# Ranks of a router's tokens: the sums over earlier tiles taken by TensorE with ones, where GpSimd kept running sums, with a new order of stages

### What does this kernel compute?

```python
x2 = layernorm(x, ln2_g, ln2_b).reshape(B * S, H)        # 1152 x 128
C = CAP_FACTOR * (T * TOP_K // E)                        # 72 slots for each of 64 experts
probs = jax.nn.softmax(x2 @ wr, axis=-1)
gate_v, gate_i = jax.lax.top_k(probs, TOP_K)             # TOP_K = 2
ef = gate_i.reshape(-1)
oh = jax.nn.one_hot(ef, E, dtype=x2.dtype)
pos = jnp.sum((jnp.cumsum(oh, axis=0) - oh) * oh, axis=1).astype(jnp.int32)   # rank of the token at its expert
keep = (pos < C).astype(x2.dtype)
buf = jnp.zeros((E, C, H), x2.dtype).at[ef, posc].add(tok)                    # rows go to slots
h = jax.nn.gelu(jnp.einsum('ech,ehf->ecf', buf, w1) + b1[:, None, :])
y = jnp.einsum('ecf,efh->ech', h, w2) + b2[:, None, :]
ys = y[ef, posc] * (gf * keep)[:, None]
```

### Which lines change?

The tile `run`, its zeroing, its nine additions on GpSimd and the semaphore `run_ready` go away. TensorE's count for a unit now starts with one matmul with ones for each tile in front of the unit, from tile 0 on, as wide as the unit (its one-hot tile broadcast over the unit's tiles); then come the matmuls within the unit. All accumulate into one bank. The ids of all rows are copied in one GpSimd instruction near the start instead of in four. The list of stages is a new one from its first line to its last; of it the first row and the last nine rows are shown.

```diff
@@ -180,36 +180,36 @@
 
 
 ORDER_FOUND = """
-    tok_z:0 tok_shift:0 tok_z:1 tok_turn:0 tok_norm_a:0 tok_norm_b:0 tok_shift:1 tok_turn:1 tok_z:2 tok_norm_a:1
-    tok_z:0 tok_shift:0 tok_z:1 tok_turn:0 tok_norm_a:0 tok_norm_b:0 tok_shift:1 tok_turn:1 tok_z:2 tok_norm_a:1
...
-    gn_center:3 moe_qk:1 gn_var:3 moe_norm_b:2 gn_rstd:3 moe_pv:0 gn_apply:3 moe_v:1 moe_scores:1 moe_out:0
-    dif_out:3 moe_turn:2 moe_peak:1 moe_lower:1 moe_qk:2 moe_v:2 rt_norm_a:0 moe_norm_a:3 moe_scores:2 rt_norm_b:0
-    moe_pv:1 moe_peak:2 rt_turn:0 moe_norm_b:3 rt_logits:0 rt_gate:0 moe_lower:2 moe_out:1 moe_turn:3 moe_pv:2
-    moe_qk:3 rt_norm_a:1 rt_norm_b:1 moe_out:2 moe_scores:3 rt_count:0 moe_v:3 moe_peak:3 rt_send_b:0 rt_turn:1
-    rt_norm_a:2 moe_lower:3 rt_logits:1 moe_pv:3 rt_send_a:0 moe_out:3 rt_norm_b:2 rt_gate:1 rt_send_c:0 rt_norm_a:3
-    rt_turn:2 rt_logits:2 rt_count:1 rt_norm_b:3 rt_turn:3 rt_gate:2 rt_turn:4 rt_logits:3 rt_send_c:1 rt_send_a:1
-    rt_flip:0 rt_count:2 rt_logits:4 rt_turn:5 rt_flip:1 rt_gate:3 rt_gate:4 rt_send_a:2 rt_bias:0 rt_send_b:1
-    rt_count:3 rt_send_a:3 rt_logits:5 rt_flip:2 rt_send_c:2 rt_gate:5 rt_count:4 rt_send_b:2 rt_count:5 rt_send_b:3
-    rt_bias:1 rt_bias:2 rt_flip:3 rt_bias:3 rt_send_c:3
+    tok_z:0 tok_shift:0 tok_z:1 tok_turn:0 tok_norm_a:0 tok_z:2 tok_shift:1 tok_norm_b:0 tok_shift:2 tok_turn:1
...
+    gn_center:3 moe_qk:1 dif_base:3 gn_var:3 moe_norm_b:2 gn_rstd:3 moe_pv:0 moe_v:1 gn_apply:3 moe_scores:1
+    moe_turn:2 moe_out:0 rt_norm_a:0 dif_out:3 moe_peak:1 moe_qk:2 moe_lower:1 rt_norm_b:0 moe_v:2 moe_norm_a:3
+    moe_scores:2 rt_turn:0 moe_pv:1 moe_peak:2 moe_norm_b:3 rt_logits:0 moe_lower:2 moe_turn:3 moe_out:1 moe_pv:2
+    moe_qk:3 rt_norm_a:1 moe_out:2 moe_scores:3 rt_norm_a:2 moe_v:3 moe_peak:3 rt_gate:0 moe_lower:3 rt_count:0
+    rt_norm_b:1 moe_pv:3 rt_turn:1 rt_send_a:0 rt_norm_b:2 rt_logits:1 rt_send_c:0 moe_out:3 rt_send_b:0 rt_gate:1
+    rt_turn:2 rt_norm_a:3 rt_norm_b:3 rt_count:1 rt_logits:2 rt_gate:2 rt_turn:3 rt_logits:3 rt_send_c:1 rt_flip:0
+    rt_count:2 rt_turn:4 rt_gate:3 rt_flip:1 rt_turn:5 rt_logits:4 rt_logits:5 rt_send_b:1 rt_gate:4 rt_gate:5
+    rt_bias:0 rt_send_a:1 rt_send_a:2 rt_count:3 rt_send_b:2 rt_count:4 rt_flip:2 rt_send_c:2 rt_send_b:3 rt_count:5
+    rt_bias:1 rt_flip:3 rt_bias:2 rt_send_a:3 rt_bias:3 rt_send_c:3
@@ -384,7 +384,6 @@
         gate = sb("gate", [TP, NT, 4])
         oh = sb("oh", [TP, NT, 2, E])
         oh_both = sb("oh_both", [TP, NT, E], BF16)
-        run = sb("run", [TP, NB + 1, E], BF16)
         before16 = sb("before16", [TP, TP], BF16)
         ones16 = sb("ones16", [TP, TP], BF16)
         cum = sb("cum", [TP, TPB, 2, E])
@@ -404,7 +403,7 @@
             tri_made before_made z_raw z_biased tok_added h_norm var rstd_ready
             normed x_turned rot_parts q_ready k_full k_ready v_ready s_full exp_done peak_ready peak_turned lowered sums_taken ctx_scaled base_ready
             ctx_ready gn_stat gn_back gn_ready out_added affine_ready hid_ready
-            mask_ready logits_ready picked run_ready slot_ready gate_in ids_in blank_made blank_sent put_ready xe_ready h_in h_full y_full ys_ready
+            mask_ready logits_ready picked slot_ready gate_in ids_in blank_made blank_sent put_ready xe_ready h_in h_full y_full ys_ready
             x2_ready src_ready stored rope_q_ready rows_doubled rt_normed gm_ready gmT_ready bias_added lam_ready square_ready gn_mean_back gn_centred
             gn_scaled placed gate_exp dve_step pool_step final_ready
            """.split()
@@ -579,10 +578,10 @@
             st.link(pool.memset(blank[:, :, :], 0.0))
             pool.memset(blank[:, :, D:D + 1], NOWHERE).then_inc(S["blank_made"], 1)
             pool.memset(mid[:, :, :], 0.0).then_inc(S["zero_made"], 1)
-            pool.memset(run[:, 0, :], 0.0).then_inc(S["run_ready"], 1)
             st.step(pool.memset(ones16[:, :], 1.0))
             pool.wait_ge(S["const_in"], 16)
             pool.tensor_copy(before16[:, :], const("before", TP)).then_inc(S["before_made"], 1)
+            pool.tensor_copy(xrow[:, :, :, :, D].rearrange("p b n k -> p (b n k)"), const("ids", TP)).then_inc(S["ids_in"], 1)
             def rsqrt(stage, b, twice=False):
 
                 pool.wait_ge(S["var"], var_of[stage, b])
@@ -639,26 +638,11 @@
                     pool.wait_ge(S["normed"], normed_count["x2", b])
                     st.link(pool.tensor_tensor(tiles(norm, b), tiles(norm, b), row("L0_attn_g2"), ALU.mult))
                     pool.tensor_tensor(tiles(norm, b), tiles(norm, b), row("L0_attn_be2"), ALU.add).then_inc(S["x2_ready"], 1)
-                if stage == "rt_gate" and b < NB - 1:
-
-                    pool.wait_ge(S["picked"], b + 1)
-                    pool.wait_ge(S["run_ready"], b + 1)
-                    g = TPB * b
-                    st.link(pool.tensor_tensor(run[:, b + 1, :], run[:, b, :], oh_both[:, g, :], ALU.add))
-                    for i in range(1, TPB):
-                        last = pool.tensor_tensor(run[:, b + 1, :], run[:, b + 1, :], oh_both[:, g + i, :], ALU.add)
-                        if i < TPB - 1:
-                            st.link(last)
-                    last.then_inc(S["run_ready"], 1)
-                if stage == "rt_gate" and b < NB:
-
-                    t = slice(TPB * b, TPB * b + TPB)
-                    pool.tensor_copy(xrow[:, b, :, :, D], const("ids", TP).rearrange("p (n k) -> p n k", k=2)[:, t, :]).then_inc(S["ids_in"], 1)
                 if stage in SENDS:
 
                     n = SENDS.index(stage)
                     u = unit_of(b, n)
-                    pool.wait_ge(S["ids_in"], b + 1)
+                    pool.wait_ge(S["ids_in"], 1)
                     pool.wait_ge(S["rows_doubled"], u + 1)
                     if b == 0:
                         pool.wait_ge(S["blank_sent"], 16)
@@ -930,15 +914,18 @@
 
                     pe.wait_ge(S["picked"], b + 1)
                     batch, g, w = unit(b)
-                    pe.wait_ge(S["run_ready"], batch + 1)
                     job = (stage, b, 0)
                     o = fill(pe, job)
-                    for j, n in enumerate(range(g.start, g.stop)):
+                    n = g.stop - g.start
+                    for earlier in range(g.start):
+                        mm(o[0:TP, 0:E * n], ones16[:, :], oh_both[:, earlier, :].unsqueeze(1).broadcast_to([TP, n, E]),
+                           start=(earlier == 0), stop=False)
+                    for j in range(n):
                         to = o[0:TP, E * j:E * j + E]
-                        mm(to, before16[:, :], oh_both[:, n, :], start=True, stop=False)
-                        for earlier in range(TPB * batch, n):
-                            mm(to, ones16[:, :], oh_both[:, earlier, :], start=False, stop=False)
-                        last = mm(to, ones16[:, :], run[:, batch, :], start=False, stop=True)
+                        for earlier in range(g.start, g.start + j):
+                            mm(to, ones16[:, :], oh_both[:, earlier, :], start=(earlier == 0), stop=False)
+                        last = mm(to, before16[:, :], oh_both[:, g.start + j, :], start=(g.start + j == 0),
+                                  stop=(j == n - 1 or g.start == 0))
                     last.then_inc(filled(job), 1)
                 elif stage == "rt_flip":
                     job = (stage, b, 0)
```

More of the change, by code:

```diff
@@ L203 @@
-    moe_norm_b:1 moe_scores:0 dif_pv2:3 moe_peak:0 dif_out:2 moe_turn:1 moe_lower:0 moe_v:0 gn_sum:3 moe_norm_a:2
-    gn_center:3 moe_qk:1 gn_var:3 moe_norm_b:2 gn_rstd:3 moe_pv:0 gn_apply:3 moe_v:1 moe_scores:1 moe_out:0
-    dif_out:3 moe_turn:2 moe_peak:1 moe_lower:1 moe_qk:2 moe_v:2 rt_norm_a:0 moe_norm_a:3 moe_scores:2 rt_norm_b:0
-    moe_pv:1 moe_peak:2 rt_turn:0 moe_norm_b:3 rt_logits:0 rt_gate:0 moe_lower:2 moe_out:1 moe_turn:3 moe_pv:2
-    moe_qk:3 rt_norm_a:1 rt_norm_b:1 moe_out:2 moe_scores:3 rt_count:0 moe_v:3 moe_peak:3 rt_send_b:0 rt_turn:1
@@ new lines @@
+    tok_z:3 tok_turn:2 src_norm_a:0 src_norm_b:0 tok_norm_a:1 tok_norm_a:2 src_turn:0 tok_norm_b:1 tok_norm_b:2
+    tok_shift:3 tok_turn:3 rope_qk:0 src_norm_a:1 src_norm_a:2 tok_norm_a:3 src_norm_b:1 rope_v:0 rope_scores:0
+    rope_peak:0 src_turn:1 src_norm_b:2 tok_norm_b:3 rope_lower:0 src_turn:2 rope_qk:1 rope_pv:0 rope_qk:2
+    rope_scores:1 rope_out:0 rope_v:1 src_norm_a:3 rope_peak:1 rope_lower:1 src_norm_b:3 x1_norm_a:0 x1_norm_b:0
+    rope_v:2 rope_pv:1 rope_scores:2 x1_affine:0 x1_turn:0 rope_out:1 net_in:0 rope_peak:2 src_turn:3 x1_norm_a:1
@@ new lines @@
+    rope_lower:2 rope_qk:3 x1_norm_b:1 rope_pv:2 x1_affine:1 net_out:0 x2_norm_a:0 x1_turn:1 rope_out:2 rope_v:3
+    rope_scores:3 rope_peak:3 x2_norm_b:0 rope_lower:3 net_in:1 x1_norm_a:2 mix_norm_a:0 x1_norm_b:2 rope_pv:3
+    net_out:1 rope_out:3 x1_turn:2 x1_affine:2 mix_norm_b:0 net_in:2 x2_norm_a:1 x1_norm_a:3 net_out:2 x2_norm_b:1
```

(12 more changed lines are left out.)

### What did one profiled run look like?

How to read it: one execution, slowest core, us unless ns; L and a number is a source line. 1 busy time by engine, 2 the same in 40 slices (tenths; PEclk the granted TensorE clock), 3 DMA queues, 4 the chain that set the end, 5 groups by cost and what they waited for, 6 DMA issues and landing times.

```text
span 408.2 us, 13028 instructions
## 1 busy us (share of the span) xinstructions
PE 333.0 (82%) x5298; PEld 287.2 (70%) x5298; DVE 211.0 (52%) x624; ACT 199.1 (49%) x556; POOL 193.8 (47%) x315
## 2 busy tenths in 40 slices
PE   8777989988668798798988866339999999999960
PEld 6545768776457576676776654329999999999950
DVE  2455675565255666748467779451333333333324
ACT  2236647666767464544676523100655555555530
POOL 3277546477871123422541567730355555555550
PEclk9989989999699996968898955558999999999995
DMA  8981110111310100100000000007589989999306
GB/s 283 374 362 55 53 38 23 53 53 52 104 53 3 55 3 3 55 4 3 2 3 3 11 21 13 18 9 223 172 308 308 310 312 322 323 323 311 122 10 173
DMA packets 17054, 50.29 MB, mean 123 GB/s; under 512 B 4150, under 2 KB 5766, under 8 KB 16868
## 3 DMA queue, kind: packets, MB, share of 16 engines
q1 hardware_dynamic: 14180, 48.14, 34.2%
q0 software_dynamic: 2816, 1.34, 1.4%
HBM read 43.96 MB, written 7.72 MB: 127 GB/s over the span
## 4 chain that ended last, share of the span: by engine, by line
PE 62%; DVE 15%; POOL 5%; issue 5%; ACT 5%; DMA 5%; SPq 1%; another core or an unknown queue 1%; POOLq 0%; DVEq 0%
PE bank L707 35%; PE scores L707 24%; DMA lambdas<-in_lambdas 4%; ACT work L1008 2%; DVE work L1235 2%; DVE mx L1225 2%; POOL rstd L596 2%; ACT norm L1008 1%; PE bank L959 1%; PE bank L716 1%; DVE stats L1164 1%; DMA ring<-expert_rows 1%; DVE pos L1318 1%; DVE h L1262 1%; DVE cum L1317 1%
## 5 line engine op out<-in xcount | busy, mean ns | idle before, releaser
L707 PE MATMUL bank<-ring,work 128*72 128x128 f32 x512 | 97.3, 274 | 0.0
L1008 ACT ACTIVATE work<-scores,b1T 128x72 f32<-128x72 f32 x256 | 61.1, 321 | 71.2 <-PE scores L707 60.1
L699 POOL DMA_INDIRECT expert_rows<-work,put_u x64 | 59.9, 935 | 63.9 <-issue 41.4
L707 PE MATMUL scores<-work,ring 128*128 128x72 f32 x512 | 89.1, 258 | 0.1
L707 PEld LDWEIGHTS scores<-work,ring 128*128 128x128 f32 x512 | 76.9, 191 | 0.3 <-issue 0.2
L1363 DVE TENSOR_SCALAR work<-bank,work 72x128 f32<-72x128 f32 x64 | 22.2, 347 | 67.8 <-PE bank L707 35.1
L707 PEld LDWEIGHTS bank<-ring,work 128*72 128x72 f32 x512 | 53.8, 145 | 0.2 <-ACT work L1008 0.2
L594 POOL TENSOR_SCALAR rstd<-mv 96x3 f32<-96x3 f32 x32 | 8.1, 252 | 68.8 <-DVE mv L1167 67.8
L707 PE MATMUL scores<-work 32*72 32x36 f32 (+1 forms) x2048 | 37.8, 243 | 2.8 <-ACT work L1008 1.6
L707 PEld LDWEIGHTS scores<-work 32*72 32x72 f32 (+1 forms) x2048 | 32.7, 134 | 7.1 <-issue 4.4
L1235 DVE RECIPROCAL work<-bank 128x288 f32<-128x288 f32 x16 | 31.2, 1952 | 9.6 <-PE bank L707 9.6
(11 more groups left out here) (150 smaller groups left out, 588.0 us busy)
## 6 DMA issues: line engine op xcount, KB each, us to landing
ring<-in_experts SPq DMA_DIRECT2D x64, 512.0 KB
work<-in_patches SPq DMA_DIRECT2D x3, 864.0 KB, 10.5
slot_rows<-hid SPq DMA_DIRECT2D x1, 2340.0 KB, 19.2
work<-slot_rows SPq DMA_DIRECT2D x7, 292.5 KB
wT<-in_weights SPq DMA_DIRECT2D x1, 1664.0 KB, 14.0
expert_rows<-mid SPq DMA_DIRECT2D x2, 576.0 KB, 17.1
ring<-expert_rows SPq DMA_DIRECT2D x4, 288.0 KB, 4.1
expert_rows<-work,put_u POOLq DMA_INDIRECT x64
```

The source lines that it names most:

```text
L699: pool.indirect_dma_start(out=ytok[:, :], out_offset=bass.IndirectOffsetOnAxis(ap=put_u[:, e:e + 1], axis=0), in_=ys[0:CAP, e % NY, :], in ...
L707: return nc.tensor.matmul(o, a, b, start=start, stop=stop)
L1008: return nc.scalar.activation(o, i, f, **kw)
```

### How fast was the old version?

| | |
|---|---|
| time, median of 3 runs | 414.66 us (410.75 to 418.03) |
| profiled execution's own time | 410.19 us |
| its span | 408.2 us |
| busy PE / DVE / ACT / POOL | 82% / 52% / 49% / 47% |
| chain that ended last, by engine | PE 62%, DVE 15%, POOL 5%, issue 5%, ACT 5%, DMA 5% |
| mean granted TensorE clock | 0.888 |

### What was predicted before the run?

With the experts fixed by TensorE, the change could reach only what precedes the last scatter, paced from 240 to 273 us by GpSimd's scatters and VectorE's router steps: 414.66 - 0.5 + 0.5 - 2 - 1 = 411.7 us, range 404 to 418 us.

### Faster or slower?

The kernel now needs 3.9% less time.

The changed kernel takes 396.24 us (median of 10 runs) where the kernel before takes 415.0 us (median of 10). The ratio is 0.9605, with a 95% interval from 0.9548 to 0.9663: 4% faster, where 411.7 us and no change beyond 2% had been forecast. Both kernels also have runs over 1.5% above their own fastest, at a lower granted clock; the ratio leaves them out and the medians do not, which is why it is not 396.24 / 415.0. Nine of the ten runs of the changed kernel lie from 393.31 to 401.71 us, and one took 471.25 us at a mean granted clock of 0.625. The profiled execution took 394.71 us, its span is 393.0 us, 15.2 us less than before. The medians lie 18.8 us apart, since the profiled execution of before was one of the faster ones; the traces can explain the 15.2 us.

A forecast was written before the change was run, and what follows sets the result against it.

The forecast's parts named there:

- the term for the list up to 240 us: Stages from 0 to 240 us: reshuffled in small swaps, neither engine order clearly better; 1 us less, with a wide band.
- The strongest way to the other side: Layers before 240 us: TensorE waits once per layer, clock falls, about 5 us, 419 us; slower by over 2% given 0.08.
- The removed sums and id copies on GpSimd: GpSimd before 247.76 us, where it mostly waits: three times about 1 us of sums and 0.2 us of copies; 0.5 us less.
- the added counting matmuls: TensorE's counts: 36 matmuls become 60, the last unit has 12 instead of 4; 0.7 us more, about 0.5 us on the path.
- The wait of the last scatters: GpSimd's scatters ending at 273.25 us: gates and counts reordered take 2 us of the 3 us wait for VectorE's slot numbers.
- the experts would not move: Experts, 290 to 390 us: TensorE busy all 100 us at full clock and nothing touched, so no change.
- nearly idle from 240 us on: Between 240 and 273 us: TensorE nearly idle at half clock; GpSimd's scatters and VectorE's small router steps set the pace.

### Why was the prediction wrong?

**The main cause.** The new list of stages made the whole gain, through the attention layers between 124 and 233 us. The kernel before with only the list exchanged took 396.96 us against 416.41 (ratio 0.954, interval 0.9459 to 0.962); the changed kernel with the old list put back took 417.12 us against 416.41 (ratio 1.0048, interval 0.9976 to 1.0119).

**The step that failed** is the term for the list up to 240 us. The prediction called it small swaps, gave it 1 us and a wide band; in the traces the last of the 16 softmax exponentials on ScalarE starts 15.9 us earlier, and no such lead is there at the 5th. A swap of neighbours in this list is not small: all four engines walk the same list, and a matmul group whose input is late holds up all that stands behind it on TensorE. Moving two stages, a value projection behind the scores and an output projection behind the next softmax's `lower` step (the scores less their peaks, right in front of an exponential), brought the 9th exponential 2.5 us nearer to the 8th and the kernel to 409.87 us against 417.63 (single runs overlap, 406.9 to 412.92 and 408.93 to 419.48). Moving only the first router stages out of the way of the last two softmaxes brought those 5.7 us nearer and the kernel to 410.96 against 417.63 (405.75 to 414.98, overlapping too). With the middle of the list alone in the new order, differential attention, it took 406.34 us against 416.41 (ratio 0.9673, interval 0.9532 to 0.9815), with only the last attention layer's part 411.81 against 416.41 (overlapping). The two parts together give some 15 of the 19 us that the list alone was worth in the same set of runs; the rest is within the spread of the runs, or in how the parts meet, and was not isolated.

**What the sum had not priced: the clock.** The prediction's sum priced waits alone; the clock stood only in its rival. In the window from the 5th to the 13th exponential, with the same 1,799 matmuls, 3.6 us of the 9.9 us won are idle time of TensorE and 6.3 us are its busy time, at a mean granted clock of 0.96 where it was 0.87. A group of 72 matmuls of the softmax chain takes 1.69 us in a stretch at the high level (2.4 GHz) and 3.10 us in one at the low level (1.2 GHz), which in the kernel before came after waits such as 2.54 us for a sum by VectorE and 1.49 us that the profile puts down to nothing. The Trainium skill, "TensorE: Matmul & The Clock Gate", section "Part 1: The HAM clock gate", says that the clock has these two states and that an engine which is not kept busy falls back to the slower one. The trace agrees on the two levels, with 1.24 us and 2.15 us for one group of 64 matmuls; but the clock also fell where TensorE had hardly paused, once after it had been busy 10.45 of 11 us. The clock was not varied by itself, so the split is read from traces, and only its idle part is steady: from the 5th to the last exponential TensorE was idle 15.66 and 15.51 us in the two traces with the old list and 10.14 and 9.93 us in the two with the new one, while its busy time with the old list was 93.77 us in one (granted clock 0.89) and 97.99 us in the other (0.85). With the new list it was 83.50 and 83.83 us, both at 0.96. That the better order raised the clock fits this, but why the clock stayed up is not shown. One pair shows what it costs: with the same order of the last layer and the same 483 matmuls, TensorE was busy 20.46 us at a granted clock of 0.76 and 16.30 us at 1.00.

**The strongest way to the other side** had the mechanism and the wrong sign. It said that a swapped stage makes TensorE wait once per layer and that its clock falls with the gaps, for 5 us. By the traces the old list was the one with more idle time and the lower clock.

**The removed sums and id copies on GpSimd**, put at 0.5 us, and **the added counting matmuls**, put at 0.5 us, cancelled, as forecast: the new count alone made no measurable difference. The last unit's 12 counting matmuls take 1.1 us, from 248.53 us to 249.67, against 0.5 us for 4 before.

**The wait of the last scatters**, of which the prediction took 2 us away, grew instead from 2.99 to 6.05 us. Both kernels wait there for the slot numbers of unit 4, and these came hardly earlier: 33.8 us after the last exponential before, 33.1 us after the change. Putting the gates of units 4 and 5 together had VectorE spend 242.72 to 247.19 us on eight small steps in front of the counts. GpSimd, relieved of its sums, was done with its earlier scatters 27.9 us after that exponential instead of 32.2, so it only waited longer, and it had six scatters left instead of four. With the new list and the sums still on GpSimd the wait was 3.71 us. From the last exponential to the last scatter it takes 41.0 us where it took 40.0. Nor was TensorE nearly idle from 240 us on, as the prediction had it: it was busy 5.99 of the first 10 us, and 3.68 of the 10 from 260 us.

**That the experts would not move** held nearly: 125.5 us from their first matmuls to the end, where it was 123.5, with the hand-over to them 2.3 us shorter.

**The range**, 404 to 418 us, leaves room for about 8 us of gain beyond the sum. A list rewritten from its first line to its last wanted a wider one on both sides.

### What carries over to other kernels?

Where several in-order engines walk one list of stages, a new list is the change, however small the rest of the diff is: look in the stretch with the longest chain for matmul groups that wait for another engine with a step of that chain queued behind them, and count each such place. When TensorE is busy 80 to 90% of a stretch at a granted clock below 1, price a wait twice, once as idle time and once as the slower matmuls that may follow it; here the second was the larger and the less steady. The Trainium skill, "Perfetto Trace Analysis", section "Optimization Strategy", advises to find the gaps on the engine that one optimizes for and what blocks it; here that led to the right places, but from the 5th to the 13th exponential the idle time alone showed only 3.6 of 9.9 us. And exchange the two halves of a change crosswise before believing either: here the new count, the half that named the change, made no difference that could be measured.

### What did the runs show of the hardware?

- The clock fell without a long pause. Between 124 and 233 us the longest idle time of TensorE in the kernel before is 2.54 us and it is busy 86% of the time, and yet the granted clock of the window from 160 to 180 us is 0.76. In the run with only the last attention layer's part of the list in the new order, TensorE was busy 10.45 of 11 us up to 216 us, at a granted clock of 1.00, and the clock of the next 8 us was 0.52.
- The spread of the runs of one kernel is wide, 409.43 to 422.65 us for the kernel before over 13 runs, and it goes with the clock: the shortest of these runs had a mean granted clock of 0.883 and the longest 0.858. The new list on the old count took 395.27 to 398.35 us over 4 runs, but the changed kernel, with the same list, also took 471.25 us once in 10 runs, at 0.625. That the list with fewer waits varies less is not shown.
- VectorE's small steps, 0.14 to 0.3 us each, wait up to 2.18 us before and 2.12 us after in the router stage with no releaser in the profile's own records, both times while GpSimd issues indirect DMAs. With the new count on the old list such a wait of 2.55 us went on for 1.7 us after GpSimd's last issue (265.56 to 267.31 us), so the issuing alone does not explain them. What holds them was not tried.
